# A graph network on one core: the residual of layer 3 through an accumulating DMA, and the turned one-hot of layers 1 and 2 by a comparison

## The diff under test

A new class compares the node numbers of the edges, which the sort now also stores as bf16 rows in DRAM and which a DMA spreads to all partitions, with each partition's own number, and so makes the turned one-hot on VectorE. It replaces `OneHot` in the first two layers. The same layers also copy x to x2 from DRAM to DRAM, four blocks of each batch in the first and three in the second. The third layer then needs neither x nor the identity product; GpSimd stores its result to x2 with an adding DMA. The third layer keeps `OneHot`.

```diff
@@ sort_and_project
+            ch.link(dve.tensor_copy(nodes[:], local))
             dve.sem_inc(dealt, 1)
...
+                pool.dma_start(graph.nodes[0:3 * P, :].rearrange("(i p) c -> p i c", p=P), nodes[:, g, 0:3, :]).then_inc(stored, 16)
+                pool.dma_start(graph.nodes[3 * P:NBK, :], nodes[0:NBK - 3 * P, g, 3, :]).then_inc(stored, 16)
@@
+class ComparedOneHot:
+    def __init__(self, nc, k, s, graph):
+        self.nc, self.k, self.graph = nc, k, graph
+        self.rows = s.sb("onehot", [P, RG, BATCH, P])
+        self.cols = s.sb("onehot_t", [P, 2, BATCH, P])
+        self.nodes = s.sb("nodes", [P, 2, BATCH * P], BF16)
...
+    make = OneHot.make
+
+    def load_nodes(self, sp, a):
+        sp.dma_start(self.nodes[:, a.q, :], self.graph.nodes[bass.ds(a.i * BATCH, BATCH), :].rearrange(
+            "(o b) e -> o (b e)", o=1).to_broadcast([P, BATCH * P])).then_inc(self.loaded[a.q], 16)
+
+    def make_turned(self, dve, a):
+        dve.wait_ge(self.loaded[a.q], (a.pairs + 1) * 16)
+        dve.tensor_scalar(self.cols[:, a.q].rearrange("p b e -> p (b e)"), self.nodes[:, a.q, :], self.k.node[:], None,
+                          ALU.is_equal).then_inc(self.made_t, 1)
+
+COPIED = (0, G0), (G0, BATCH)
@@ gat_layer
-        hot = OneHot(nc, k, s, graph)
+        hot = ComparedOneHot(nc, k, s, graph)
@@ gat_layer, SyncE
+            def copy_x(a, last=False):
...
+                    v, w = (t[bass.ds(a.i * (BATCH * P), BATCH * P), :].rearrange("(b p) f -> b (p f)", p=P) for t in (x_copy, x))
+                    sp.dma_start(v[lo:hi, :], w[lo:hi, :]).then_inc(x_copied, 16)
...
+                    sp.wait_ge(hot.made_t, a.i + 3)
+                    hot.load_nodes(sp, a.plus(RG))
                 store(a)
+                copy_x(a, after == 0)
...
+            sp.wait_ge(x_copied, 16 * (NBATCH + (hi == BATCH)))
@@ gat_layer, VectorE
+                    if b == 6 and after >= 3:
+                        dve.wait_ge(spread, (a.i + 2) * 2)
+                        hot.make_turned(dve, a.plus(3))
@@ gat_layer, TensorE
-                pe.wait_ge(hot.copied, a.i * 2 + (g + 1))
+                pe.wait_ge(hot.made_t, a.i + 1)
...
-                    if b == 0 and after >= 2:
-                        hot.turn(pe, a.plus(2), 0)
                     if b == 1 and after >= 2:
                         spread_er(a.plus(2), 0)
-                        hot.turn(pe, a.plus(2), 1)
@@ gat_layer, ScalarE
-                    if b == 0 and after >= 2:
-                        hot.copy(act, a.plus(2), 0)
-                    if b == 1 and after >= 2:
-                        hot.copy(act, a.plus(2), 1)
@@ last_gat_layer, GpSimd
+            def store(a):
+
+                pool.wait_ge(averaged, (a.i + 1) * BATCH + AHEAD)
+                pool.sem_inc(passed, 1)
+                pool.dma_start(x_out[bass.ds(a.i * (BATCH * P), BATCH * P), :].rearrange("(b p) f -> p b f", p=P),
+                               x_rows[:, a.s], accum_op=ALU.add).then_inc(stored[a.s], 16)
...
+            def batch(a, after):
+                if after >= RG:
+                    gather(a.plus(RG))
+                store(a)
@@ last_gat_layer, SyncE
-                if after >= 2:
-                    load_x(a.plus(2), after == 2)
-                store(a)
                 if after >= RG:
+                    sp.wait_ge(averaged, (a.i + 1) * BATCH + AHEAD)
                     load_own(a.plus(RG))
                     soft.load_walls(sp, a.plus(RG))
@@ last_gat_layer, VectorE
+                if b == 0:
+                    dve.wait_ge(stored[a.s], a.round * 16)
                 dve.tensor_tensor(x_rows[:, a.s, b, :], sums(a, b)[:, 0:F], rows[:, a.s, b, 1, 0:F],
                                   ALU.add).then_inc(averaged, 1)
@@ last_gat_layer, TensorE
-                if b == 0:
-                    pe.wait_ge(x_loaded[a.s], (a.round + 1) * 32)
-                nc.tensor.matmul(sums(a, b)[:, 0:F], k.ident[:], x_rows[:, a.s, b, :],
-                                 start=False, stop=False, skip_group_check=True)
```

More of the change, by code:

```diff
@@ L88, in _ @@
                       allow_small_or_imprecise_dtypes=True).then_inc(filled, 1)
-            pool.wait_ge(filled, 2)
+            pool.iota(k.node[:], pattern=[[1, 1]], base=0, channel_multiplier=1,
+                      allow_small_or_imprecise_dtypes=True).then_inc(filled, 1)
+            pool.wait_ge(filled, 3)
             pool.affine_select(out=k.ident[:], in_=k.ones[:], compare_op=ALU.is_equal, fill=0.0,
@@ L98, in _ @@
         def _(dve):
-            dve.wait_ge(filled, 4)
+            dve.wait_ge(filled, 5)
             dve.tensor_copy(k.ones_b[:], k.ones[:]).then_inc(cast, 1)
@@ L112, in __init__ @@
         self.out_dma = [s.sem(f"out_dma{i}") for i in range(RING_OUT)]
+        self.out_count = [0] * RING_OUT
         self.crowded = s.sb("crowded", [P, 1], I32)
@@ L117, in __init__ @@
         self.iota_f = s.sb("iota", [P, P])
+        self.node = s.sb("node", [P, 1])
         self.ones_b = s.sb("ones_b", [P, P], BF16)
@@ L142, in __init__ @@
         self.edges = dram(f"edges{tag}", (2 * P + 2, P))
+        self.nodes = dram(f"nodes{tag}", (NBK, P), BF16)
 MIDDLE = 196 * P
@@ L227, in sort_and_project @@
         both = s.sb("both", [P, NG, BC, WALL + 1])
+        nodes = s.sb("nodes", [P, NG, BC, P], BF16)
         p_cross = [s.ps(f"p_cross{i}", [P, 512]) for i in range(2)]
@@ L330, in _ @@
                                                 bounds_check=2 * P + 1, oob_is_err=False).then_inc(fetched, 16)
-            for i, n in enumerate((16 * NG * BC * 2, 64, 64)):
+            for i, n in enumerate((16 * NG * BC * 2, 64, 128)):
                 k.pool_count[i] += n
@@ L337, in _ @@
                 pool.dma_start(graph.walls[3 * P:NBK, :], both[0:NBK - 3 * P, g, 3, 0:WALL]).then_inc(stored, 16)
-            pool.wait_ge(stored, stored_before + 64)
+                pool.dma_start(graph.nodes[0:3 * P, :].rearrange("(i p) c -> p i c", p=P), nodes[:, g, 0:3, :]).then_inc(stored, 16)
+                pool.dma_start(graph.nodes[3 * P:NBK, :], nodes[0:NBK - 3 * P, g, 3, :]).then_inc(stored, 16)
+            pool.wait_ge(stored, stored_before + 128)
         @block.vector
@@ L1048, in copy, with gat_layer @@
                             self.p_turn[:, 0:n * P]).then_inc(self.copied, 1)
-def gat_layer(nc, k, graph, table_in, layer, table_out):
+class ComparedOneHot:
[4 more added lines that the diff above has]
+        self.nodes = s.sb("nodes", [P, 2, BATCH * P], BF16)
+        self.made, self.made_t = s.sem("hot"), s.sem("hot_t")
+        self.loaded = [s.sem(f"nodes_loaded{i}") for i in range(2)]
+    make = OneHot.make
[7 more added lines that the diff above has]
+COPIED = (0, G0), (G0, BATCH)
+def gat_layer(nc, k, graph, table_in, layer, table_out, x, x_copy):
     with ExitStack() as ctx:
@@ L1074, in gat_layer @@
         stored = [s.sem(f"stored{i}") for i in range(2)]
+        x_copied = s.sem("x_copied")
         block = ctx.enter_context(nc.Block())
@@ L1112, in store @@
                              out_rows[:, a.q]).then_inc(stored[a.q], 16)
+            lo, hi = COPIED[layer]
+            def copy_x(a, last=False):
+                if last:
+                    n0 = (NBATCH - 1) * BATCH * P
+                    lo_row, hi_row = n0 + lo * P, min(n0 + hi * P, N)
+                    sp.dma_start(x_copy[lo_row:hi_row, :], x[lo_row:hi_row, :]).then_inc(x_copied, 16)
+                    if hi == BATCH:
+                        sp.dma_start(x_copy[N:NP, :], x[0:NP - N, :]).then_inc(x_copied, 16)
+                else:
+                    v, w = (t[bass.ds(a.i * (BATCH * P), BATCH * P), :].rearrange("(b p) f -> b (p f)", p=P) for t in (x_copy, x))
+                    sp.dma_start(v[lo:hi, :], w[lo:hi, :]).then_inc(x_copied, 16)
             def first():
@@ L1116, in first @@
                     soft.load_walls(sp, Batch(0, h))
+                for h in range(2):
+                    hot.load_nodes(sp, Batch(0, h))
+                for h in range(2, RG):
+                    sp.wait_ge(hot.made_t, h - 1)
+                    hot.load_nodes(sp, Batch(0, h))
                 for h in range(RG):
@@ L1193, in first @@
                     hot.make(dve, Batch(0, h))
+                for h in range(3):
+                    if h == 2:
+                        dve.wait_ge(spread, 2)
+                    hot.make_turned(dve, Batch(0, h))
                 for h in range(2):
@@ L1257, in spread_er @@
             def spread_er(a, g):
-                pe.wait_ge(hot.copied, a.i * 2 + (g + 1))
+                pe.wait_ge(hot.made_t, a.i + 1)
                 for j in range(G0 if g == 0 else BATCH - G0):
                     b = g * G0 + j
-                    last = nc.tensor.matmul(each_er[:, b, :], hot.cols[:, g, j, :],
+                    last = nc.tensor.matmul(each_er[:, b, :], hot.cols[:, a.q, b, :],
                                             k.er[:, bass.ds((a.i * BATCH + b) * (2 * HEADS), 2 * HEADS)],
```

(49 more changed lines are left out.)

## What the kernel has to compute

```python
h = relu(layernorm(x))
for i in range(3):                                  # _gat_layer
    g = (h @ W[i]).reshape(N, 8, 32)
    el, er = einsum(g, al[i]), einsum(g, ar[i])     # one number per node and head
    e = leaky_relu(el[src] + er[dst], 0.2)
    a = segment_softmax(e, dst)
    h = segment_sum(g[src] * a[:, :, None], dst) + b[i]
    if i < 2: h = leaky_relu(h, 0.01)
x = x + h                                           # the residual of the third layer
h = relu(layernorm(x))
# q, k, v = h @ Wq.T + bq, ...; softmax over edges of q[row] . k[col]; weighted sum of v; @ Wo.T + bo
x = x + that
```

## Where the time went without the edit

| | |
|---|---|
| time, median of 3 runs | 5248.55 us (5244.57 to 5249.78) |
| the profiled execution's own time | 5240.44 us |
| its span in the profile | 5238.8 us |
| TensorE busy | 4876.1 us (93%) |
| VectorE busy | 4676.3 us (89%) |
| ScalarE busy | 2112.3 us (40%) |
| GpSimd busy | 2105.4 us (40%) |
| mean granted clock of TensorE | 0.976 |

### One profiled run, no edit

How to read it: one execution, slowest core, us unless ns; L and a number is a source line. 1 busy time by engine, 2 the same in 40 slices (tenths; PEclk the granted TensorE clock), 3 DMA queues, 4 the chain that set the end, 5 groups by cost and what they waited for, 6 DMA issues and landing times. The chain is left out here.

```text
span 5238.8 us, 107088 instructions
## 1 busy us (share of the span) xinstructions
PE 4876.1 (93%) x23802; PEld 3584.3 (68%) x23802; DVE 4676.3 (89%) x14090; ACT 2112.3 (40%) x7228; POOL 2105.4 (40%) x1778
## 2 busy tenths in 40 slices
PE   4999799999989999997899897999999988999998
PEld 3777577777767777775666664555555556888887
DVE  7998699999979999997888886888888878999998
ACT  2565355555545555551111112333333323444443
POOL 0001344444444444426555541122112116777774
PEclk9999899999989999998999998999999998999999
DMA  4666454545445545437777775767677758999997
GB/s 134 204 219 209 132 159 155 161 155 159 147 130 163 157 155 163 154 124 225 239 239 241 239 215 188 230 226 233 223 236 231 228 204 226 248 242 246 241 246 158
DMA packets 928150, 1032.31 MB, mean 197 GB/s; under 512 B 78344, under 2 KB 845184, under 8 KB 928008
## 3 DMA queue, kind: packets, MB, share of 16 engines
q1 hardware_dynamic: 787448, 846.49, 49.9%
q0 software_dynamic: 140560, 184.23, 15.5%
HBM read 691.90 MB, written 469.55 MB: 222 GB/s over the span
## 5 line engine op out<-in xcount | busy, mean ns | idle before, releaser
L1092 POOL DMA_INDIRECT kept_rows<-table,gat_place x784 | 813.7, 1038 | 932.8 <-DVE gat_mean L1174 631.0
L1929 PE MATMUL qkv_product<-w_qkv,qkv_hidden_t 128*128 128x256 f32 (+1 forms) x3136 | 1079.8, 487 | 19.3 <-DVE qkv_rows L1819 18.3
L1289 PE MATMUL gat_p_next<-kept_w_gat,gat_mean_t 128*128 128x280 f32 x3136 | 880.9, 403 | 0.0
L1929 PEld LDWEIGHTS qkv_product<-w_qkv,qkv_hidden_t 128*128 128x128 f32 x3136 | 566.4, 191 | 254.3 <-issue 190.9
L1289 PEld LDWEIGHTS gat_p_next<-kept_w_gat,gat_mean_t 128*128 128x128 f32 x3136 | 577.5, 190 | 151.4 <-DVE gat_mean_t L1181 41.1
L1768 POOL TENSOR_TENSOR kept_rows<-qkv_xin,b_o_row 128x1792 f32<-128x1792 f32 x56 | 224.3, 4006 | 937.1 <-DMA out<-kept_rows 873.6
L1428 POOL DMA_INDIRECT kept_rows<-table,gat_place x392 | 427.0, 1089 | 377.9 <-DVE gat_x_rows L1514 176.0
L1997 POOL DMA_INDIRECT kept_rows<-kv_table,dot_place x392 | 448.4, 1144 | 248.9 <-DVE dot_mean L2105 107.6
L1354 ACT COPY gat_out_rows<-gat_p_next 128x264 f32<-128x264 f32 x784 | 297.4, 379 | 602.4 <-PE gat_p_next L1289 602.4
L1271 PE MATMUL gat_p_sum<-kept_rows,gat_onehot 128*128 128x264 f32 x1568 | 504.3, 404 | 20.5 <-DVE kept_rows L1158 3.1
L1345 ACT ACTIVATE gat_mean_t<-gat_p_mean,kept_b_col 128x128 f32<-128x128 f32 x1568 | 496.0, 372 | 52.1 <-PE gat_p_mean L1280 45.8
(11 more groups left out here) (261 smaller groups left out, 9966.1 us busy)
## 6 DMA issues: line engine op xcount, KB each, us to landing
kept_rows<-table SPq DMA_DIRECT2D x168, 896.0 KB, 5.1
table<-gat_out_rows SPq DMA_DIRECT2D x112, 924.0 KB, 4.3
kv_table<-qkv_rows SPq DMA_DIRECT2D x56, 1792.0 KB, 9.5
table<-order_rows_out SPq DMA_DIRECT2D x56, 924.0 KB, 4.2
q_table<-qkv_rows SPq DMA_DIRECT2D x56, 924.0 KB, 4.3
kept_er<-q_table SPq DMA_DIRECT2D x56, 924.0 KB
x<-gat_x_rows SPq DMA_DIRECT2D x56, 896.0 KB, 5.0
dot_own_v<-kv_table SPq DMA_DIRECT2D x56, 896.0 KB, 9.3
```

The source lines that it names most:

```text
L1092: pool.indirect_dma_start(rows[:, a.s, b, 0, :], None, table_in, bass.IndirectOffsetOnAxis(place[:, a.s, b:b + 1], 0), bounds_check=N - 1, ...
L1289: last = nc.tensor.matmul(p_next[q][:, 0:WCOLS], mean_t[:, ring(a, b), c, :], k.w_gat[:, layer + 1, c, :], start=(c == 0), stop=(c == 1))
L1929: last = nc.tensor.matmul(product[m][out][:, 0:cols], hidden_t[:, r, c, :], w[:, c, :], start=(c == 0), stop=(c == 1))
```

## Forecast, written ahead of the run

VectorE was to bound the first two layers and GpSimd the third: 5248.55 + 19 + 4, less about 10 for the chance that GpSimd hides some, gave 5262 us; range 5200 to 5320.

## On the chip

The kernel now needs 4.9% more time.

The changed kernel takes 5507.48 us (median of 4 runs, 5489.86 to 5519.02) against 5248.27 us before: 1.0492 times as long, with a 95% interval of 1.0463 to 1.0521. The time lies above the forecast range. The profiled execution took 5519.02 us, with a span (first to last instruction) of 5517.4 us and a mean granted clock of 0.889, where before it was 0.976; the two spans differ by 278.6 us, the medians by 259.2.

The account below looks back on a forecast made before the run.

Parts of the forecast that it names:

- First two layers, arithmetic of the engines: Layers 1 and 2: TensorE falls to about 14.0 us a batch, VectorE bounds at 15.35, +19 us over 112 batches.
- The 4 us put down for the sort: The sort: gains stores and a cast, about 4 us more.
- Third layer, what bounds it: Third layer: VectorE alone would allow 12.45 us a batch, but GpSimd bounds at 13.7, so nothing gained.
- GpSimd's share: Third layer: GpSimd's gathers take 10.2 us a batch, the store with the rest and gaps 3.5 us, 13.7 in all.
- the forecast's other case: Third layer: the store hides on GpSimd, VectorE sets 12.45 us a batch, 67 us less, kernel 5205 us; faster 0.31.
- Copies of x: Layers 1 and 2: the copies go where DMA is half busy and count as free.

## Review

### Why the prediction was wrong

The main cause of the loss is TensorE's clock in the third layer. The change took the product of x with the identity from TensorE, seven a batch, and the layer went from 760.0 to 891.0 us, because the granted clock there fell from 0.98 to 0.51, the 1.2 GHz level. With an extra product of the same size, whose output nobody reads, the clock was 0.98 again and the layer took 758.4 us. The second cause is code fetching: in the second layer VectorE stood some 5.6 us at each of the 12 returns of its loop, and 64 memsets of a spare tile ahead of that loop, which shift its code, took 99 us off the first two layers.

**First two layers, arithmetic of the engines: right in kind, a little too large.** The forecast had the comparison at 0.65 us and a batch of 15.35 us, bounded by VectorE. The comparison took 0.669 us, and a batch of the first layer 15.22 us, with VectorE busy in 97% of it and TensorE in 98%, so the two are close. With the second layer's loop shifted, the two layers took 1732.0 us, 7 us more than before; the forecast was 19. The first layer alone went from 844.7 to 845.8 us. The 4 us put down for the sort came out: the first layer began 3.6 us later.

**Second layer: missed altogether.** The forecast looked at instructions by their durations and took it that a longer loop costs its instructions alone. In the program as built VectorE's loop grew from 301 to 314 instructions in the second layer, and from 300 to 313 in the first. The first layer's loop did not stall; the second's did, at every return of the loop. There the queue q14, which brings instructions, moved 55 packets between 1560 and 2340 us instead of 2, of about 8 KB each (0.45 MB in 55), five for each of the 11 turns in that stretch; in the 11 us around a stall it moved two or three. At this length the place decided, since shifting the same loop by 64 instructions took the packets back to 4 and the stalls away. The granted clock fell to 0.50 in each of the 12 stalls, and TensorE started the next turn at half clock. Three windows of 4 us around one stall of the changed kernel (length, busy PE, PEld, DVE, ACT, POOL, then the clock):

```profile
1646.00:1650.00 4.00, 3.83 (x18) 2.47 (x17) 3.97 (x12) 2.25 (x9) 3.29 (x3) 1.00 0.90 305
...
1654.00:1658.00 4.00, 1.04 (x3) 0.79 (x4) 1.72 (x6) 0.00 (x0) 0.00 (x0) 0.50 0.04 11
1658.00:1662.00 4.00, 4.00 (x20) 3.36 (x19) 2.62 (x9) 0.50 (x3) 1.23 (x2) 0.69 0.00 0
```

The loss that the shift took back, 99 us over 12 returns or 8.3 us each, is more than the stall of 5.6 us; the dip of the clock is the likely reason, but no run has the stall without it. The Trainium skill, in "Runtime: NRT & Kernel Launch", section "Instruction fetch mechanics", says that a taken branch to code outside the pages at hand makes the engine wait while they are fetched by DMA. The traces agree: 5.41 to 5.94 us at a return of the loop, with two or three packets of instructions around it. That the unshifted loop touches one fetched unit too many is only inferred; where the units begin and end was not measured.

**Third layer, what bounds it: the step that failed.** The forecast let TensorE's work shrink at an unchanged clock, and asked only whether VectorE (12.45 us a batch) or GpSimd (13.7) would bound. TensorE bounded instead: busy for 875.11 of 891 us at clock 0.51, 15.9 us a batch. The layer begins at half clock in both kernels. Before the change TensorE was busy without a break from 2389.1 us until after the rise, and the clock rose to full some 12 us after the layer's first product. With the lighter load TensorE had short gaps from the start (busy for 4.60 of the 5 us from 2505 us), and the clock stayed low for nearly all of the layer. At the low level TensorE held everything up: VectorE, with the same work in both kernels, was busy for 667.68 of 891 us. That the load decides is shown by the extra product; what exactly kept the clock down while TensorE was busy for 98% of the time stays open. The Trainium skill, in "TensorE: Matmul & The Clock Gate", part 1, says that the slow clock is the default and that activity releases it. The runs agree in so far as one product more per block brought 0.51 to 0.98.

**GpSimd's share: mis-sized, and without effect.** The store was put at 3.5 us a batch with the gaps around it; the store itself took 1.77, and with the extra product and the memsets in place, so at full clock, GpSimd's gathers still waited 79.6 us for VectorE over 650 us. The forecast had nothing gained in this layer. With the extra product that is what came out (758.4 us against 760.0), but there TensorE had its old load, so it does not bear out GpSimd as the bound. What the layer takes at full clock without that load was not measured, since the clock did not rise; the forecast's other case, VectorE at 12.45 us a batch, stays untested.

**Copies of x: free, as forecast, in the first layer, and nearly so in the second.** The first layer took 845.8 us with the copies and 846.6 in the kernel without them. The second, with its stalls in both kernels, took 947.0 with them and 939.0 without, a single run. With the copies and the shifted loop the two layers together took 1732.0 us. At the end of the third layer the adding store costs some 7 us: from its last product to the first of the projection it was 42.8 to 44.1 us in the four kernels with that store, 36.6 and 36.7 in the two without.

**The projection: 12 to 31 us more in all five kernels, seen but not settled.** Its code is unchanged. The figures are from one profiled execution of each kernel, while the times of the changed kernel spread over 29 us. VectorE's product of a node's own rows (`qkv_own`) is held up where it meets GpSimd's addition of 1792 columns. The timeline of the changed kernel shows one such meeting:

```profile
3799.84 3.98 POOL L1819 TENSOR_TENSOR kept_rows<-qkv_xin,b_o_row 128x1792 f32<-128x1792 f32 x1 [16.80 <-DMA out<-kept_rows]
3800.16 3.94 DVE L1876 TENSOR_TENSOR qkv_own<-qkv_rows 128x256 f32<-128x256 f32 x1
3804.03 0.41 DVE L1843 BATCH_NORM_STATS2 qkv_stats<-qkv_xin 128x6 f32<-128x256 f32 x1
```

That instruction takes 0.42 us elsewhere. Summed over the stage it took 289.5 us before and 337.7 in the changed kernel, and in the six kernels the stage is the longer, the larger this sum: 289.5 and 1124.2, 310.0 and 1135.8, 326.0 and 1143.5, 328.6 and 1146.2, 337.7 and 1151.9, 341.5 and 1154.8 us. The Trainium skill, in "SBUF — State Buffer", section "Terms", says that VectorE and GpSimd lock a shared pair of ports and that the loser blocks; the meeting above agrees. Why the two meet at a worse moment after the change was not tried.

### What to carry to other kernels

Before taking work from TensorE, look at the granted clock of the stage, above all at how it rises after the stage's first waits: here a stage from which seven products a batch were taken lost half its clock (0.98 to 0.51), and TensorE bounded although its work had shrunk. An extra product that nobody reads is a quick test of it. When an engine's loop grows, look after the change for idle time ended by "issue" at the loop's first line, and at the packets of the instruction queues; a shift of the code ahead of the loop, with everything else as it was, tests whether the place of the code is the cause. A stall can cost more than its length: here 8.3 us for 5.6, with TensorE's clock down at each.

### What the runs showed of the hardware that was not expected

- TensorE's half clock lasted for nearly the whole of a stage of 891 us in which TensorE was busy 98% of the time by the profile; before the change it kept the full clock for nearly all of the stage with TensorE busy 90% of it. Busy time alone did not show which level the clock would take.
- Products with no use, 7 a batch, made the kernel 132 us faster (5507.48 to 5375.22 us).
- 64 VectorE memsets of one column, ahead of the second layer's loop, made it 96 us faster (5507.48 to 5411.26 us, a single run); the packets of code in 780 us of that layer fell from 55 to 4.
- One VectorE instruction of 0.42 us took 3.94 us beside a GpSimd addition of 3.98 us.
